# Splitting the experts' weights during the last batch, and one unbroken pipeline of token blocks

## The chip, the cores and the metric

The kernel runs on 1 core of a Trainium2 chip, as one launch. The metric is the device time of that core in microseconds (us), the median of the runs taken. PE is TensorE, DVE is VectorE, ACT is ScalarE, POOL is GpSimd and SP is SyncE, whose queue issues most of the DMAs.

## The reference

One pre-norm transformer layer in float32 on x of 8 batches, 512 tokens, width 128:

```python
x = x + attention(layernorm(x))     # 16 heads of 64, softmax over 512 keys, output projection Wp + bp
x = x + ffn(layernorm(x))
# ffn(x):
xn  = rms_norm(x, scale)
ids = argmin(dist2(xn, centroids))  # one of 8 experts per token
for e in range(8):
    a, g = split(xn @ up_w[e])      # 128 -> 2 x 256
    y = (a * silu(g)) @ down_w[e]   # 256 -> 128
    out = where(ids == e, y, out)
return out + x
```

## The kernel before

**Attention.** The program goes batch by batch (LAST is batch 7), and each batch through 8 stages i, one for each pair of heads. In stage i, PE makes the four pieces of the scores of pair i (`scores(i, u)`, L1043 and L1049) with the maxima of pair i+1 between them (L1032), then the product of probabilities and values of pair i-1 (`attend`, L1060), a piece of the values (L1022 to L1024), and the projections to queries and keys of pair i+2 (L1016 to L1018). ACT makes the exponentials (L1270) and rounds the queries and keys (`high`, L1265). DVE takes maxima (L1394), copies the values (`value_copy`, L1399) and makes the remainders of queries and keys (`low`, L1389). POOL adds up probabilities (L1555, L1559) and scales outputs (L1566). Float32 factors are split in a rounded high part and a remainder, so a product takes three matmuls.

Two waits of PE matter below: `scores(i, 1)` needs the value copy of stage i-1, since it writes over its bank, and `maxima(1)` behind it needs the last `low` of stage i-1, for the same reason.

**Routing.** What chooses an expert for each token of batch b-1, and sends the rows, sorted by expert, to a table in DRAM, runs inside the stages of batch b. For batch 7 it runs inside the block loop.

**Experts.** The sorted rows are worked in 40 blocks of 128 rows (`COUNT`), each of one expert. Blocks 0 to 15 (`EARLY`) hold rows of batches 0 to 6 alone. Where blocks 16 to 39 lie is known only when batch 7 has been routed, by a table that DVE makes (`tables(dve, 1)`). In iteration j of the loop, PE does the up product of block j (L605 to L607), transposes the hidden rows of block j-1 (L583), transposes the input of block j+2 (L576) and does the down product of block j-2 (L623, L626). ACT and DVE follow, block by block, and POOL sends the rows out (L816). Work on batch 7 hangs in this loop as hooks.

**Order.** Each engine runs its own queue in program order. All waits are on semaphores and all places are written by hand.

The weights of the experts are loaded in the stages 0 to 3 of batch 7 (L493). Their high parts (`up_high`, L653) are made by ACT, the remainders (`up_low`, L751) by DVE, both in the stages 6 and 7. The down weights (L498, L658, L757) follow.

## Time and profile before

| what | value |
|---|---|
| median of 3 runs | 984.7 us (982.26 to 994.72) |
| the profiled execution | 984.97 us |
| its span (first to last instruction) | 983.2 us |
| PE busy | 915.2 us (93%) |
| DVE, POOL, ACT busy | 687.0, 663.3, 500.0 us |
| mean granted clock of PE | 0.979 |

The span is what the trace covers, and 1.8 us of the profiled time lie around it. All times of the trace are us from the start of the span. In a timeline a row gives the start, the duration from the first to the last of the instructions put together, the engine, the line, the operation, what it writes and reads, the number of instructions, and in brackets how long the engine had sat idle and for whom. Instructions of an engine overlap a little, so a row's duration is slightly longer than the distance to the next row.

### The profile page before, as it was taken

Reading aid. Unit: us, or ns where it says so; the run is one execution under the profiler, and the core shown is the slowest. Engines: PE = TensorE matmul, PEld = TensorE weight load, DVE = VectorE, ACT = ScalarE, POOL = GpSimd, SP = SyncE. Lnnn points to the kernel's source line nnn. Section 1 sums busy time; section 2 is a strip of 40 time slices with the busy share of each in tenths; the row PEclk is TensorE's granted clock in tenths of the full one; section 3 lists DMA queues with packets and bytes.
Section 4 is the critical chain, followed back from the end, with each engine's and each line's share of the span. In section 5 each row is a group of like instructions: output and inputs, shape, how many; then the busy total and the mean of one; then the engine's idle time right before and its main releaser. Section 6 shows DMA issues by size and latency. Waiting matters only on the chain.

```text
span 983.2 us, 16052 instructions
## 1 busy us (share of the span) xinstructions
PE 915.2 (93%) x5204; PEld 539.6 (55%) x5204; DVE 687.0 (70%) x1126; ACT 500.0 (51%) x796; POOL 663.3 (67%) x414
## 2 busy tenths in 40 slices
PE   4999999999999999999999999999998999798695
PEld 2655545555555555655555555555555555446473
DVE  4685647787578748784878667874787777867674
ACT  3555536655375546643664547454753365525242
POOL 3677666858587658776785858675875768626464
PEclk9999999999999999999999999999998999999797
DMA  4411111101000101111010100010110222232530
GB/s 75 103 41 23 23 24 24 23 23 44 22 22 22 44 1 23 22 38 27 22 22 22 44 22 22 22 44 6 31 26 13 79 60 72 67 78 57 137 94 24
DMA packets 70628, 39.12 MB, mean 40 GB/s; under 512 B 40369, under 2 KB 59957, under 8 KB 70592
## 3 DMA queue, kind: packets, MB, share of 16 engines
q1 hardware_dynamic: 63648, 31.31, 13.7%
q0 software_dynamic: 2816, 6.32, 2.0%
q10 hardware_dynamic: 4128, 1.05, 0.6%
q8 instruction: 19, 0.31, 0.1%
q14 instruction: 17, 0.14, 0.1%
HBM read 29.45 MB, written 9.19 MB: 39 GB/s over the span
## 4 chain that ended last, share of the span: by engine, by line
PE 69%; issue 8%; DVE 8%; POOL 6%; DMA 4%; SPq 3%; ACT 2%; POOLq 0%; DVEq 0%; ACTq 0%
PE W L1060 16%; PE logits L1043 14%; PE W L1086 6%; PE logits L1032 5%; PE logits L1049 4%; PE logits L1070 3%; POOL prob_sums L1559 2%; PE W L1016 2%; PE W L1017 2%; PE W L1018 2%; SPq L954 2%; DMA den<-den_rows 2%; PE logits L1022 2%; PE W L623 2%; DVE negmax L1394 2%
## 5 line engine op out<-in xcount | busy, mean ns | idle before, releaser
L1559 POOL TENSOR_TENSOR prob_sums<-prob_sums,probs 128x1024 f32<-128x1024 f32 x127 | 302.8, 2384 | 12.0
L1270 ACT ACTIVATE probs<-logits 128x1024 f32<-128x1024 f32 x256 | 262.4, 1026 | 73.6 <-PE logits L1049 49.4
L1555 POOL TENSOR_TENSOR prob_sums<-probs 128x1024 f32<-128x1024 f32 x64 | 152.3, 2380 | 211.8 <-ACT probs L1270 208.1
L1394 DVE TENSOR_REDUCE negmax<-logits 128x2 fp32r<-128x1024 f32 x193 | 231.4, 1213 | 55.5 <-PE logits L1032 53.9
L1060 PE MATMUL W<-probs,V 128*64 128x512 f32 x1024 | 234.8, 601 | 0.0
L1043 PE MATMUL logits<-qk 64*128 64x512 f32 x1536 | 228.3, 402 | 4.0 <-DVE qk L1389 3.4
L1043 PEld LDWEIGHTS logits<-qk 64*128 64x128 f32 x1536 | 131.8, 185 | 64.0 <-issue 37.1
L1060 PEld LDWEIGHTS W<-probs,V 128*64 128x64 f32 x1024 | 68.3, 137 | 128.1 <-issue 120.3
L1399 DVE COPY V<-logits 128x512 f32<-128x512 f32 x62 | 42.7, 689 | 132.1 <-PE logits L1024 131.8
L1265 ACT ACTIVATE qk<-W 128x512 fp32r<-128x512 f32 x126 | 75.3, 598 | 94.7 <-PE W L1018 88.5
L1275 ACT ACTIVATE out_T<-W 128x512 f32<-128x512 f32 x62 | 37.1, 598 | 154.8 <-PE W L1060 154.2
L1389 DVE TENSOR_TENSOR qk<-W,qk 128x512 fp32r<-128x512 f32 x126 | 86.8, 691 | 32.7 <-ACT qk L1265 31.7
L1049 PE MATMUL logits<-shift,one_row 64*128 64x512 f32 x512 | 102.9, 397 | 3.7 <-DMA shift<-negmax 3.7
L1032 PE MATMUL logits<-qk 64*128 64x512 f32 x386 | 91.7, 473 | 0.7 <-ACT qk L1265 0.7
L1394 DVE TENSOR_REDUCE negmax<-W 128x2 fp32r<-128x1024 f32 x63 | 77.3, 1226 | 1.3 <-PE W L1032 1.3
L1032 PEld LDWEIGHTS logits<-qk 64*128 64x128 f32 x386 | 59.7, 306 | 32.2 <-ACT probs L1270 24.9
L1566 POOL TENSOR_TENSOR out_T<-out_T,rden_rows 128x1024 f32<-128x1024 f32 x31 | 74.8, 2412 | 3.5 <-DMA rden_rows<-rden_rows_dram 3.5
L1049 PEld LDWEIGHTS logits<-shift,one_row 64*128 64x128 f32 x512 | 48.5, 185 | 16.1 <-DMA shift<-negmax 5.5
L1086 PE MATMUL W<-out_T,wp 128*128 128x512 f32 x128 | 57.1, 598 | 0.0
L1016 PE MATMUL W<-xT_hi,weights 128*128 128x512 f32 x126 | 51.7, 410 | 1.5 <-ACT xT_hi L1252 1.5
L1017 PE MATMUL W<-xT_lo,weights 128*128 128x512 f32 x126 | 50.8, 403 | 0.0
L1018 PE MATMUL W<-xT_hi,weights 128*128 128x512 f32 x126 | 50.7, 402 | 0.0
(199 smaller groups left out, 1139.8 us busy)
## 6 DMA issues: line engine op xcount, KB each, us to landing
rden_rows<-rden_rows_dram SPq DMA_DIRECT2D x62, 256.0 KB, 3.9
probs<-sorted_rows_dram SPq DMA_DIRECT2D x40, 64.5 KB, 1.9
staging<-sorted_rows_dram SPq DMA_DIRECT2D x40, 64.0 KB, 1.8
sorted_rows_dram<-filling SPq DMA_DIRECT2D x16, 128.5 KB, 3.4
x_all<-in_x SPq DMA_DIRECT2D x8, 256.0 KB, 3.9
shift<-negmax SPq DMA_DIRECT2D x128, 2.0 KB, 2.0
den<-den_rows SPq DMA_DIRECT2D x124, 2.0 KB
x_all<-in_up_w SPq DMA_DIRECT2D x6, 256.0 KB, 2.9
```

What stands on the lines that cost most here:

```text
L1032: mm = pe.matmul(out[:, hh, :], hi["q"][own, p % 2, j:512:4], hi["k"][own, p % 2, :], start=True, stop=True)
L1043: pe.matmul(out[:, hh, :], left["k"][own, slot, keys], right["q"][own, slot, :], start=start, stop=False)
L1049: mm = pe.matmul(out[:, hh, :], one_row[own, :], shift[own, slot, :], start=False, stop=True)
L1060: mm = pe.matmul(out[64 * hh:64 * hh + 64, :], V[:, blk, 64 * h:64 * h + 64], probs[:, p % 2, hh, blk, :], start=(blk == 0), stop=(blk == ...
L1086: mm = pe.matmul(out, wp[:, p, :], out_T[:, p, :], start=(p == 0), stop=(p == PAIRS - 1))
L1265: nc.scalar.activation(hi[w][:, p % 2, :], projected(w, head), ACT.Copy).then_inc(s["hi_done"], 1)
L1270: nc.scalar.activation(probs[:, p % 2, :, u, :], logits_area(u)[:, :, :], ACT.Exp, scale=0.125).then_inc(s["exp_done"], 1)
L1389: nc.vector.tensor_tensor(lo[w][:, p % 2, :], projected(w, head), hi[w][:, p % 2, :].bitcast(F32), ALU.subtract).then_inc(s["lo_done"], 1)
L1394: nc.vector.tensor_reduce(negmax[:, p % 2, :, j], maxima_area(j, head)[:, :, :], AX.X, ALU.max, negate=True).then_inc(s["max_done"], 1)
L1555: nc.gpsimd.tensor_tensor(total, probs[:, p % 2, :, 0, :], probs[:, p % 2, :, 1, :], ALU.add).then_inc(s["sums_step"], 1)
L1559: nc.gpsimd.tensor_tensor(total, total, probs[:, p % 2, :, u, :], ALU.add).then_inc(s["sums_step"], 1)
L1566: nc.gpsimd.tensor_tensor(own, own, rden_rows[:, :, :], ALU.mult).then_inc(s["scaled"], 1)
```

## The change

The change does four things.

1. The up weights are split during the stages 0 to 7 of batch 7, one expert after another, with one semaphore for each load. The high parts go to a buffer of their own, and the remainders and the down weights take the places of the attention's weights. In stages 0 to 3 ACT's `up_high(i)` stands at the end of stage i, and DVE's `up_low(i)` stands ahead of the value copy of the same stage. The down weights come in four quarters, loaded in stage 5.
2. Four of the eight pieces of the last output projection go to stage 6 of batch 7, in another bank.
3. The work on batch 7 in the block loop sits in other iterations (hooks), and the block table is made in three parts, in the iterations 9, 10 and 11.
4. The loop runs over all 40 blocks without emptying itself between block 15 and block 16.

```diff
...
-    up_hi = weights[:, 0:NE * sh.F2]
-    up_lo = sb("up_lo", [P, NE * sh.F2], F32R)
-    down_rows = weights[:, NE * sh.F2:2 * NE * sh.F2]
+    up_hi = sb("up_hi", [P, NE * sh.F2], F32R)
+    up_lo = weights[:, NE * sh.F2:2 * NE * sh.F2]
+    down_rows = weights[:, 0:NE * sh.F2]
     down = down_rows.rearrange("f (c s d) -> f c s d", s=2, d=D)
-    HALF = NE * CH // 2
+    QUARTER = NE * CH // 4
...
+    s_up = [sem(f"f_up_in{i}") for i in range(NE)]
+    s_down = [sem(f"f_down_in{i}") for i in range(4)]
+    UP_ORDER = (4, 5, 6, 7, 0, 1, 2, 3)
...
+    def load_up(sp, n):
+        if n == 0:
...
-        sp.dma_start(up_raw(e), dram["up_w"][e]).then_inc(s["up_in"], 16)
-
...
+        sp.dma_start(up_raw(UP_ORDER[n]), dram["up_w"][UP_ORDER[n]]).then_inc(s_up[n], 16)
...
+    def load_down(sp, q):
+
+        sp.wait_ge(s["up_lo_done"], q + 1)
...
-        for j in range(RUN, EARLY):
+        for j in range(RUN, EARLY - 2):
             load_rest(sp, regs[1], j)
...
+        for j in range(EARLY - 2, EARLY):
+            load_rest(sp, regs[1], j)
         sp.wait_ge(s["tables_ready"], 2 * TABLES)
...
         for j in range(COUNT):
-            first, end = phase_of(j)
-            if j == first and first:
-                transpose_block(pe, j)
-                transpose_block(pe, j + 1)
             up(j)
-            if j > first:
-                transpose_hidden(pe, j - 1)
-            if j + 2 < end:
+            if j:
+                transpose_hidden(pe, j - 1, projection_read)
+            if j + 2 < COUNT:
                 transpose_block(pe, j + 2)
-            if j - 2 >= first:
+            if j >= 2:
                 down_product(j - 2)
             if j in hooks:
                 hooks[j]()
-            if j == end - 1:
-                transpose_hidden(pe, j)
+            if j == COUNT - 1:
+                transpose_hidden(pe, j, projection_read)
                 down_product(j - 1)
                 down_product(j)
...
-    def up_high(act, e):
-        act.wait_ge(s["up_in"], 16 * NE)
+    def up_high(act, n):
+        act.wait_ge(s_up[n], 16)
+        e = UP_ORDER[n]
         cols = slice(e * sh.F2, e * sh.F2 + sh.F2)
         nc.scalar.activation(up_hi[:, cols], up_raw(e), ACT.Copy).then_inc(s["up_hi_done"], 1)
...
+    def down_high(act, q):
+        act.wait_ge(s_down[q], 16)
...
-            first, end = phase_of(j)
-            if j == first and first:
-                xb_hi(act, j)
-                xb_hi(act, j + 1)
...
-            if j > first:
+            if j:
                 hidden_hi(j - 1)
-            if j + 2 < end:
+            if j + 2 < COUNT:
                 xb_hi(act, j + 2)
...
-    def tables(dve, phase):
-
...
+    def count_blocks(dve, phase):
+
+        step(dve, nc.vector.tensor_tensor(tokens[:, :], routing.next_row[:, :], routing.region[:, :], ALU.subtract))
...
+        step(dve, nc.vector.tensor_scalar(tokens[:, :], tokens[:, :], 1.0 / P, None, ALU.mult))
+        step(dve, nc.vector.tensor_tensor(over[:, :, :], along_tile(tokens[:, :], bl.TOKEN_TILES),
+                                          across(block_no[:, 1 - phase:1 - phase + bl.TOKEN_TILES], NE),
...
+        step(dve, nc.vector.tensor_reduce(counts, over[:, :, :], AX.X, ALU.add))
+
+    def order_blocks(dve, phase):
...
+        step(dve, nc.vector.tensor_scalar(skip[:, :], counts, -1.0, float(bl.REGION_BLOCKS), ALU.mult, ALU.add))
...
+        step(dve, nc.vector.tensor_tensor(past[:, 0:n, :], along_tile(block_no[:, 0:n], NE), across(behind, n), ALU.is_ge))
+
+    def place_blocks(dve, phase):
...
+        step(dve, nc.vector.tensor_reduce(expert[:, 0:n], past[:, 0:n, :], AX.X, ALU.add))
+        step(dve, nc.vector.tensor_tensor(past[:, 0:n, :], past[:, 0:n, :], across(skip[:, :], n), ALU.mult))
+        step(dve, nc.vector.tensor_scalar(expert[:, 0:n], expert[:, 0:n], float(NE - 1), None, ALU.min))
+        step(dve, nc.vector.tensor_reduce(start_f[:, 0:n], past[:, 0:n, :], AX.X, ALU.add))
...
+    def up_low(dve, n):
+        dve.wait_ge(s["up_hi_done"], n + 1)
+        e = UP_ORDER[n]
...
-            first, end = phase_of(j)
-            if j == first and first:
-                xb_lo(dve, j)
-                xb_lo(dve, j + 1)
...
-                    if last and i == 7:
-                        experts.load_down(sp, 0)
-                        experts.load_down(sp, 1)
+                    if last and i == 5:
+                        for q in range(4):
+                            experts.load_down(sp, q)
...
+                    if last and i == 6:
+                        pe.wait_ge(s["max_done"], 32 * b + 31)
+                        out_project(area[1][:, 1, :], range(4), lambda p: (s["scaled"], 4 * b + 1 + p // 2))
...
-            last_denominators(area[1][:, 1, :], [prob_sums[:, 1], probs[:, 1, :, 3, :]])
+            last_denominators(SIDE2, [prob_sums[:, 1], probs[:, 1, :, 3, :]])
             experts.transpose_block(pe, 0)
             experts.transpose_block(pe, 1)
+            out_project(area[1][:, 1, :], (4, 5), lambda p: (s["scaled"], 4 * LAST + 3))
             pe.wait_ge(*routing.bank_read("places", LAST - 1))
             pe.wait_ge(*routing.bank_read("totals", LAST - 1))
-            out_project(W0, range(6), lambda p: (s["scaled"], 4 * LAST + 1 + p // 2))
             pe.wait_ge(s["last_scaled"], 1)
             attend(W1, 7, LAST)
             experts.products(pe, {
-                0: lambda: out_project(W0, (6, 7), lambda p: (s["last_scaled"], p - 5)),
-                2: lambda: transpose_out(W0, LAST),
-                8: lambda: routing.transpose_rows(pe, W0, LAST),
-                10: lambda: routing.centroid_products(pe, W0, rowT, LAST),
-                12: lambda: routing.places(pe, W0[:, 0:32], W0[:, 64:72], LAST),
-            })
+                0: lambda: out_project(area[1][:, 1, :], (6, 7), lambda p: (s["last_scaled"], p - 5)),
+                1: lambda: transpose_out(W0, LAST),
+                6: lambda: routing.transpose_rows(pe, W0, LAST),
+                8: lambda: routing.centroid_products(pe, W0, rowT, LAST),
+                9: lambda: routing.places(pe, W0[:, 0:32], W0[:, 64:72], LAST),
+            }, (s["proj_copied"], NB))
...
-                    if last and i == 6:
-                        for e in range(4):
-                            experts.up_high(act, e)
...
-                    if last and i == 6:
-                        for e in range(4, 8):
-                            experts.up_high(act, e)
-                    if last and i == 7:
-                        experts.down_high(act, 0)
-                        experts.down_high(act, 1)
+                    if last and i >= 6:
+                        experts.down_high(act, 2 * i - 12)
+                        experts.down_high(act, 2 * i - 11)
                     if not (last and i >= 6):
                         high("q", i + 2, b)
                         high("k", i + 2, b)
+                    if last and i < 4:
+                        experts.up_high(act, i)
+                    elif last and i < 6:
+                        experts.up_high(act, 2 * i - 4)
+                        experts.up_high(act, 2 * i - 3)
...
-                1: lambda: proj_copy(W0, LAST),
-                6: lambda: routing.normalise(act, LAST, TILES * LAST),
-                8: lambda: routing.rows_hi(act, W0, rowT, LAST),
-                9: lambda: routing.squares_r(act, LAST),
+                0: lambda: proj_copy(area[1][:, 1, :], LAST),
+                3: lambda: routing.normalise(act, LAST, TILES * LAST, (1,)),
+                4: lambda: routing.normalise(act, LAST, TILES * LAST, (0,)),
+                6: lambda: routing.rows_hi(act, W0, rowT, LAST),
+                7: lambda: routing.squares_r(act, LAST),
...
-                        for e in range(4, 8):
-                            experts.up_low(dve, e)
+                        experts.up_low(dve, 7)
+                        experts.down_low(dve, 1)
...
-                    if last and i == 6:
-                        for e in range(4):
-                            experts.up_low(dve, e)
+                        experts.count_blocks(dve, 0)
+                        experts.order_blocks(dve, 0)
+                        experts.place_blocks(dve, 0)
...
+                        if last and i in (0, 1, 2, 3, 5):
+                            experts.up_low(dve, i - (i == 5))
+                        if last and i == 6:
+                            experts.up_low(dve, 5)
+                            experts.up_low(dve, 6)
+                            experts.down_low(dve, 0)
...
-                nc.vector.reciprocal(rden_rows[:, pair - 6, :], area[1][:, pair - 6, :]).then_inc(s["last_rden"], 1)
+                nc.vector.reciprocal(rden_rows[:, pair - 6, :], area[1][:, 0, :] if pair == 6 else SIDE2).then_inc(s["last_rden"], 1)
+                if pair == 6:
+                    experts.down_low(dve, 2)
                 if pair == 7:
-                    experts.down_low(dve, 1)
+                    experts.down_low(dve, 3)
                     experts.xb_lo(dve, 0)
                     experts.xb_lo(dve, 1)
...
-                if pair == 6:
-                    experts.down_low(dve, 0)
-
...
-                experts.tables(dve, 1)
+                experts.count_blocks(dve, 1)
...
-                2: add_residual,
-                8: lambda: routing.rows_lo(dve, W0, rowT, LAST),
-                10: choose_experts,
-                12: place_rows,
+                1: add_residual,
+                6: lambda: routing.rows_lo(dve, W0, rowT, LAST),
+                8: choose_experts,
+                9: place_rows,
+                10: lambda: experts.order_blocks(dve, 1),
+                11: lambda: experts.place_blocks(dve, 1),
...
+            routing.inverse_std(pool, LAST)
             experts.rows_out(pool, {
-                0: lambda: routing.inverse_std(pool, LAST),
-                4: lambda: routing.scaled_rows(pool, LAST),
-                5: lambda: routing.residual(pool, LAST, TILES * LAST),
-                10: lambda: routing.send(pool, LAST),
+                1: lambda: routing.scaled_rows(pool, LAST),
+                2: lambda: routing.residual(pool, LAST, TILES * LAST),
+                6: lambda: routing.send(pool, LAST),
             })
```

**DVE, stage 0 of batch 7**, where it stands before the values are copied (`V`) and the queries and keys get their remainders (`qk`). Before:

```order
L1405 RECIPROCAL rden<-den 128x16 [waits scaled,den_in]
L1394 TENSOR_REDUCE negmax<-logits 128x2 [waits mx_done] x2
L1399 COPY V<-logits 128x512 [waits v_done]
L1389 TENSOR_TENSOR qk<-W,qk 128x512 [waits hi_done] x2
L1394 TENSOR_REDUCE negmax<-logits 128x2 [waits mx_done]
```

After the change (the `weights<-x_all,up_hi` row is `up_low(0)`):

```order
L1416 RECIPROCAL rden<-den 128x16 [waits scaled,den_in]
L1405 TENSOR_REDUCE negmax<-logits 128x2 [waits mx_done] x2
L762 TENSOR_TENSOR weights<-x_all,up_hi 128x512 [waits f_up_hi_done]
L1410 COPY V<-logits 128x512 [waits v_done]
L1400 TENSOR_TENSOR qk<-W,qk 128x512 [waits hi_done] x2
L1405 TENSOR_REDUCE negmax<-logits 128x2 [waits mx_done]
```

`up_low(0)` now stands between the maxima and the value copy, and waits for ACT's `up_high(0)`.

**ACT, the end of stage 0 of batch 7**, up to the exponentials of stage 1, after the change:

```order
L1281 ACTIVATE probs<-logits 128x2x512 [waits st_done] x4
L1286 ACTIVATE out_T<-W 128x512 [waits av_done]
L1276 ACTIVATE qk<-W 128x512 [waits qk_done] x2
L657 ACTIVATE up_hi<-x_all 128x512 [waits f_up_in0]
L1281 ACTIVATE probs<-logits 128x2x512 [waits st_done] x4
```

`up_high(0)` stands behind both `high` instructions of the stage (`qk<-W`). Before, the exponentials followed these directly.

**DVE, stages 6 and 7 of batch 7**, from the last maxima to the choice of experts for batch 6 (`chosen`). Before:

```order
L1394 TENSOR_REDUCE negmax<-logits 128x2 [waits mx_done] x2
L751 TENSOR_TENSOR up_lo<-x_all,weights 128x512 [waits f_up_hi_done] x4
L305 TENSOR_REDUCE least<-dist 128x4
L306 TENSOR_TENSOR near<-dist,least 128x32 [waits r_route_step]
L308 TENSOR_TENSOR near<-near,rank 128x32 [waits r_route_step]
L309 TENSOR_REDUCE first<-near 128x4 [waits r_route_step]
L310 TENSOR_TENSOR chosen<-near,first 128x32 [waits r_route_step]
L751 TENSOR_TENSOR up_lo<-x_all,weights 128x512 [waits f_up_hi_done] x2
L751 TENSOR_TENSOR up_lo<-staging,weights 128x512 [waits f_up_hi_done]
L751 TENSOR_TENSOR up_lo<-xn,weights 128x512 [waits f_up_hi_done]
```

After the change:

```order
L1405 TENSOR_REDUCE negmax<-logits 128x2 [waits mx_done] x2
L306 TENSOR_REDUCE least<-dist 128x4
L307 TENSOR_TENSOR near<-dist,least 128x32 [waits r_route_step]
L309 TENSOR_TENSOR near<-near,rank 128x32 [waits r_route_step]
L310 TENSOR_REDUCE first<-near 128x4 [waits r_route_step]
L311 TENSOR_TENSOR chosen<-near,first 128x32 [waits r_route_step]
L762 TENSOR_TENSOR weights<-x_all,up_hi 128x512 [waits f_up_hi_done] x2
L768 TENSOR_TENSOR weights<-x_all,weights 128x4x128 [waits f_down_hi_done]
L762 TENSOR_TENSOR weights<-x_all,up_hi 128x512 [waits f_up_hi_done]
L768 TENSOR_TENSOR weights<-x_all,weights 128x4x128 [waits f_down_hi_done]
L336 TENSOR_TENSOR place<-W,next_row 128x32 [waits r_place_done]
L338 TENSOR_TENSOR mine<-place,chosen 128x32 [waits r_place_step]
```

The choice comes first now, and the splits (three of up, two of down) follow it.

**PE, the border between block 15 and block 16.** Before, from the last two down products to the up product of block 16:

```order
L623 MATMUL W<-weights,qk 128x256
L623 ISA [waits f_result_ready,f_act_lo_done]
L623 MATMUL W<-weights,qk 128x256
L626 MATMUL W<-weights,qk 128x128
L626 ISA
L626 MATMUL W<-weights,qk 128x128
L623 MATMUL W<-weights,qk 128x256
L576 MATMUL logits<-ident,staging 128x128 [waits f_xbT_lo_done,f_xb0]
L576 MATMUL logits<-ident,staging 128x128 [waits f_xbT_lo_done,f_xb1]
L598 TENSOR_LOAD up_at [waits f_tables_ready]
L593 ISA [waits f_act_done,f_xbT_lo_done]
L605 MATMUL logits<-weights,qk 128x512
```

After the change, block 16 is transposed (`f_xb0`) inside iteration 14:

```order
L614 MATMUL logits<-up_hi,qk 128x512
L590 MATMUL logits<-ident,prob_sums 128x128 [waits f_act_lo_done,f_act_done]
L590 MATMUL logits<-ident,prob_sums 128x128
L581 MATMUL logits<-ident,staging 128x128 [waits f_xbT_lo_done,f_xb0]
L630 ISA [waits f_result_ready,f_act_lo_done]
L630 MATMUL W<-weights,qk 128x256
L633 MATMUL W<-weights,qk 128x128
L633 ISA
L633 MATMUL W<-weights,qk 128x128
L630 MATMUL W<-weights,qk 128x256
```

The two down products and the two transposes that stood alone between the blocks have gone, and the input of block 16 is waited for two iterations earlier than its up product.

## Rows read from the trace of the kernel before

**Rows 1.** Timeline of PE: ends of waits, first ups of blocks 0, 18, 39.

```profile
211.84 0.47 PE L1022 MATMUL logits<-weights,xT_hi 128*128 128x512 f32 x1 [2.14 <-issue]
...
849.63 0.50 PE L1049 MATMUL logits<-shift,one_row 64*128 64x512 f32 x2 [1.44 <-DMA shift<-negmax]
...
858.72 0.21 PE L320 MATMUL W<-chosen,earlier 128*128 128x32 bf16 x1 [5.35 <-DVE chosen L310]
...
867.34 5.32 PE L1086 MATMUL W<-out_T,wp 128*128 128x512 f32 x12
...
876.17 0.50 PE L605 MATMUL logits<-weights,qk 128*128 x1
...
915.05 0.69 PE L583 MATMUL logits<-ident,prob_sums 128*128 128x128 f32 x2 [5.04 <-DVE prob_sums L786]
...
927.76 0.48 PE L605 MATMUL logits<-weights,qk 128*128 x1
...
967.71 0.40 PE L605 MATMUL logits<-weights,qk 128*128 x1
```

**Rows 2.** Window: start:end, length, busy of each engine, PEclk, DMA share, GB/s.

```profile
858.70:863.00 4.30, 4.28 (x18) 1.53 (x20) 4.20 (x10) 0.00 (x0) 0.43 (x2) 0.53 0.13 39
```

**Rows 3.** Timeline of ACT, batch 7: `high`, later exponentials and denominators.

```profile
770.13 1.30 ACT L1265 ACTIVATE qk<-W 128x512 fp32r<-128x512 f32 x2 [0.99 <-PE W L1018]
...
788.27 1.30 ACT L1265 ACTIVATE qk<-W 128x512 fp32r<-128x512 f32 x2 [0.99 <-PE W L1018]
...
800.94 1.30 ACT L1265 ACTIVATE qk<-W 128x512 fp32r<-128x512 f32 x2 [0.99 <-PE W L1018]
...
812.02 1.30 ACT L1265 ACTIVATE qk<-W 128x512 fp32r<-128x512 f32 x2 [0.99 <-PE W L1018]
...
826.97 4.52 ACT L1270 ACTIVATE probs<-logits 128x1024 f32<-128x1024 f32 x4 [0.53 <-PE logits L1049]
...
838.63 0.60 ACT L1281 ACTIVATE den_rows<-logits 128x512 f32<-128x512 f32 x1 [0.49 <-PE logits L1070]
```

**Rows 4.** Timeline of PE, batch 7: the second scores of stages 1 to 4.

```profile
771.99 0.86 PE L1043 MATMUL logits<-qk 64*128 64x512 f32 x6
...
791.13 0.85 PE L1043 MATMUL logits<-qk 64*128 64x512 f32 x6
...
802.79 0.86 PE L1043 MATMUL logits<-qk 64*128 64x512 f32 x6
...
815.34 0.85 PE L1043 MATMUL logits<-qk 64*128 64x512 f32 x6
```

**Rows 5.** Timeline of POOL, batch 7, stages 0 and 2.

```profile
768.13 4.93 POOL L1559 TENSOR_TENSOR prob_sums<-prob_sums,probs 128x1024 f32<-128x1024 f32 x2
...
801.24 1.67 POOL L227 TENSOR_TENSOR rstd<-varps,power 128x8 f32<-128x8 f32 x1 [0.44 <-DVE varps L221]
```

**Rows 6.** Timeline of DVE: stages 0, 6 and 7 of batch 7.

```profile
769.44 0.69 DVE L1399 COPY V<-logits 128x512 f32<-128x512 f32 x1 [2.49 <-PE logits L1024]
...
845.30 10.44 DVE L751 TENSOR_TENSOR up_lo<-x_all,weights 128x512 fp32r<-128x512 f32 x4
...
855.87 2.12 DVE L306 TENSOR_TENSOR near<-dist,least 128x32 f32<-128x32 f32 x1
...
859.78 0.68 DVE L751 TENSOR_TENSOR up_lo<-staging,weights 128x512 fp32r<-128x512 f32 x1
...
861.83 3.36 DVE L1495 RECIPROCAL rden_rows<-logits 128x512 f32<-128x512 f32 x1
```

**Rows 7.** Timeline of DVE: row numbers of batch 7, end of the table.

```profile
908.90 0.17 DVE L342 CAST row_of<-row_f 128x4 int32<-128x4 f32 x1
...
914.49 0.36 DVE L740 TENSOR_SCALAR start<-start_f 128x24 int32<-128x24 f32 x1
```

**Rows 8.** Timeline of SP: the first loads of blocks 16 and on.

```profile
920.43 4.73 SPq L518 DMA_DIRECT2D staging<-sorted_rows_dram  x8
```

**Rows 9.** DMA issues of the page: operation, count, KB each, us to landing.

```profile
staging<-sorted_rows_dram SPq DMA_DIRECT2D x40, 64.0 KB, 1.8
```

114 lines of the change are left out of this document (50 added, 64 removed).

## The prediction

> **What bounds the kernel now.** I read the table of engines first: PE is busy for 93% of the span, so what counts is where PE waits and where it runs at the lower clock. The timeline of PE shows it dense through the batches and open only at the end. The waits over 1 us from batch 7's stage 6 on are three: 1.44 us for a row of maxima, 5.35 us for the choice of experts (`chosen`), 5.04 us for DVE while it makes the block table [rows 1]. After the second, PE's windows show a granted clock of 0.53, so 4.30 us go by for 2.3 us of work at full speed [rows 2]. The chain of waits ends on PE and its partners in the block loop, so each us that PE gets back there is a us of the end, and each new wait of PE ahead of it is a us lost.
>
> Why `chosen` was late: DVE had four remainders of the up weights ahead of it, 10.44 us for four, 2.6 us each, where the same operation alone takes 0.68 us [rows 6]. A sum of POOL takes 2.5 us (4.93 us for two) [rows 5]. So a DVE operation that reads two operands in SBUF can be held up for one running operation of POOL. The choice itself shows the same, 2.12 us for 128x32 elements [rows 6].
>
> **Part 1, the splits inside the stages 0 to 5: +6.8 us.** The value copy of stages 0 to 3 now stands behind `up_low(i)`, this waits for `up_high(i)`, and that stands behind the two `high` of ACT. Behind the waiting DVE instruction stand the value copy and the two `low`, and PE waits for these in the next stage: for the copy with `scores(i+1, 1)`, for the second `low` with `maxima(1)`. From the start of the two `high`, the copy's end comes 1.30 (both `high`) + 0.6 (`up_high`, the size of one of them) + 0.68 (`up_low`) + 0.65 (the copy) = 3.25 us later [rows 3, 6]. Against the start of the second scores [rows 4]:
> - stage 0 to 1: 770.13 + 3.25 = 773.4. POOL's sum runs until 773.06, and `up_low` could start at 772.0 only, so 1.0 us comes on top: 774.4. PE wanted to start at 771.99: 2.4 us.
> - stage 1 to 2: 788.27 + 3.25 = 791.5 against 791.13: 0.4 us.
> - stage 2 to 3: 800.94 + 3.25 = 804.2 against 802.79: 1.4 us.
> - stage 3 to 4: 812.02 + 3.25 = 815.3 against 815.34: nothing, 0.1 us with the rounding.
>
> The two `low` then take 1.3 us, where PE's scores take 0.9 us, so `maxima(1)` waits 0.4 us more each time: 2.8 + 0.8 + 1.8 + 0.5 = 5.9 us. Stage 4 has two `up_high` (1.2 us) in a gap of 0.53 us before the exponentials, and PE waits for the first of these: 0.6 us. In stage 5 they push the denominators' copy by 0.7 us, of which PE feels 0.3 us [rows 3]. `up_low(4)` in stage 5 finds its high part ready and lies in a gap. The sum is 6.8 us.
>
> Bounds: without POOL's 1.0 us it is 5.8 us. At the other end POOL is first in stage 2 as well (its short operation ends at 802.9 and a sum-sized one follows [rows 5]), 2.4 us more, and PE's clock falls after the two longest waits, 2.0 us each by [rows 2], so 13.2 us. I take no fall, since after 2.14 us of idle time at 211.84 the next matmul took 0.47 us, no longer than block 0's first up, 0.50 us, which followed no wait [rows 1]. The loads themselves are where they were. The four loads of the down weights move to stage 5 on SP, where they stand behind the row of maxima and ahead of the denominators' loads, and I cost them at nothing.
>
> The Trainium skill (TensorE: Matmul & The Clock Gate, Part 1: The HAM clock gate) says that the throttled state is the default and that sustained activity releases it, and the trace agrees with the granted clock of the stretch that follows the wait of 5.35 us, 0.53 [rows 2] being nearly all at 1.2 GHz.
>
> **Part 2, the end of the attention: -7.1 us.** The choice is now ahead of the splits, so `chosen` comes about 3.1 us after 845.3, before PE asks for it. Four pieces of the output projection, 4/6 of 5.32 us = 3.5 us [rows 1], go into the place where the 1.44 us of wait was. They are the same work in the same stretch, so PE's side wins 1.44 + 5.35 + 2.0 (clock) = 8.8 us, and block 0 could start at 867.4 instead of 876.17. DVE's side is later: 845.3 + 3.1 (choice) + five splits + place of rows (0.9 us, with one held operation 2.7) and then two reciprocals of 3.36 us, two splits, one product and the first `xb_lo`, 3.36 + 0.65 + 0.65 + 3.36 + 0.65 + 0.25 = 8.9 us. Of the five splits I count three held (2.6 us each) and two free (0.65 us), since POOL stands idle a while for the exponentials that the projection delays: 9.1 us. The sum gives 869.1, so 7.1 us are won. Bounds: 8.8 us by PE's side. With all five splits and one more of the small operations held, DVE comes to 875.4, and 0.8 us are won.
>
> **Part 3, the loop: -4.7 us.** From block 0's first up (876.17) to block 18's (927.76) go 51.6 us. A bare iteration takes 1.90 us: (967.71 - 927.76) / 21 [rows 1]. The row numbers of batch 7 were ready at 909.07 [rows 7], 32.9 us after block 0, in iteration 12. Now they stand in iteration 9, three iterations of some 2.4 us earlier (32.9 us over 13 or 14 iterations with their hooks): 25.6 us. The first load of block 16 was issued 11.4 us after them, at 920.43 [rows 8], when POOL's four sends had landed, not when the table was done (914.85 [rows 7]). It takes some 1.9 us to land [rows 9]. The sends and the fills are the same, so block 16 can be transposed 13.5 us after the row numbers. DVE is no later: the table's other 5.8 us and three iterations, 5.8 + 5.7 = 11.5 us. The transpose stands in iteration 14, and behind it stand one down product (some 0.7 us, four matmuls) and iterations 15, 16 and 17: block 18 starts at 25.6 + 13.5 + 0.7 + 5.7 = 45.5 us, 6.1 us less than 51.6. From this I take 1.4 us for a lower clock: the table's three parts make three short waits for PE, and then one of 2 us. Half of the price in [rows 2] and a little is my choice. Result: 4.7 us.
>
> Bounds: nothing, where the load comes 5 us later. Up to 10 us, where neither data nor clock costs anything. What moves within the first iterations (residual one iteration earlier, the normalisation in two parts of 4 instead of 8 instructions) changes who is late, DVE in iteration 2, ACT in iterations 3 to 5, by less than 1 us in both directions, and I take nothing. After block 18 nothing is changed.
>
> **Sum.** 6.8 - 7.1 - 4.7 = -5.0 us against the profiled execution's 984.97 us (span 983.2 us, 1.8 us around it): **980.0 us**. The median of the runs shown is 984.7 us, 0.3 us below that execution, which changes nothing.
>
> **The rivals.**
> - *DVE is held by POOL each time (17%).* It ends slower than before. The splits in the stages 6 and 7 all fall into POOL's sums, so part 2 wins 0.8 us instead of 7.1, and in stage 2 the split waits for POOL's scaling, 2.4 us. 980.0 + 6.3 + 2.4 = 988.7 us. It decides from 5 us of such time on, which is two or three operations held more than I count. For it: 2.6 us each, four times in a row [rows 6]. Against it: POOL has gaps while it waits for exponentials.
> - *The loop pays in full (20%).* The loads come as DVE is done (11.5 us, not 13.5) and the clock stays up: 3.4 us more, 976.6 us. For it: block 16's loads no longer compete with an emptied loop's burst. Against it: the sends took 11.4 us.
> - *Block 16 is late (13%).* SP must issue the row loads of blocks 14 and 15 ahead of block 16's, and block 15's waits for the output of block 7, which POOL issues behind the four sends. If this lands 5 us late, the pipeline is stopped as long as emptying it took: 984.7 us, no change.
> - *The waits of part 1 don't reach PE (5%).* Then 973.2 us. Only a different order than the one shown would do that.
>
> The remaining 45% are the forecast, between about 977 and 983 us.
>
> The Trainium skill (SBUF — State Buffer, SBUF: two separate sides) calls what DVE and GpSimd share an exclusive lock that the one that starts first holds for its whole instruction while the other fully blocks. It speaks against putting a two-operand subtraction of DVE into each stage where POOL is summing. By that rule the first rival is the likelier the more POOL is busy, and the trace agrees with 2.6 us against 0.68 us.
>
> **Range and chances.** The range takes in the rivals on both sides up to the point where about a fifth is left out: 973 to 988 us. A change of less than 2% (19.7 us) is about what can't be told from none here. Beyond it lie below 965.3 us only all bounds at once (4%), above 1004.7 us only something not seen in the rows (3%), and 93% lie within.
>
> **What would show it.** Right: the value copies in stages 0 to 3 stand behind a wait of DVE for ACT's `up_high`, and PE shows waits of 2.4, 0.4 and 1.4 us before the second scores of stages 1, 2 and 3. The wait of 5.35 us is gone and block 0's first up comes at about 876 again, the two first parts having cancelled. No empty stretch at block 16, but one wait of some 2 us for its data in iteration 14, and block 18 at about 922. Wrong: PE dense through stages 1 to 4 (part 1), block 0 after 880 (part 2), block 16's transposed input more than 4 us after PE asks for it (part 3).

## The result and the profile after

The changed kernel took 981.6 us in the median, the kernel before 985.9 us beside it on the same chip: a ratio of 0.9946, 95% interval 0.9921 to 0.9971. So it is faster by 0.5%, which is within 2%. The forecast was 980.0 us. Its profiled execution has a span of 979.5 us, 3.7 us less than before.

Single executions of either kernel differ by 1 to 2%, and by chip as well, and the traces of e0, e2 and e7 below are of such long executions (spans of 992.3, 990.9 and 995.8 us), so a few us are better read in a stretch of the trace that leaves out the batches 0 to 6. I use five marks of PE: the first scores of stage 0 of batch 7, those of stage 6, block 0's first up, block 18's first up, and the end. Before, they stand at 759.65, 838.43, 876.17, 927.76 and 983.2 us, and from the first to the last go 223.55 us. After, it is 218.55 us: 5.0 us less, which is the forecast's sum. The 1.3 us between this and the difference of the spans lie ahead of batch 7, in code that is the same.

Timeline of PE in the changed kernel (start, length, engine, line, operation, what it waited for), at the places of [rows 1] and [rows 4]:

```profile
775.67 0.97 PE L1051 MATMUL logits<-qk 64*128 64x512 f32 x6 [2.15 <-DVE V L1410]
795.78 0.97 PE L1051 MATMUL logits<-qk 64*128 64x512 f32 x6 [0.34 <-DVE V L1410]
809.19 0.96 PE L1051 MATMUL logits<-qk 64*128 64x512 f32 x6 [1.18 <-DVE V L1410]
822.20 0.96 PE L1051 MATMUL logits<-qk 64*128 64x512 f32 x6 [0.27 <-DVE V L1410]
...
854.99 3.70 PE L1094 MATMUL logits<-out_T,wp 128*128 128x512 f32 x8
858.62 0.96 PE L1051 MATMUL logits<-qk 64*128 64x512 f32 x6
...
863.00 0.19 PE L321 MATMUL W<-chosen,earlier 128*128 128x32 bf16 x1
...
875.69 0.49 PE L612 MATMUL logits<-up_hi,qk 128*128 x1 [0.24 <-DVE qk L773]
...
916.94 0.47 PE L581 MATMUL logits<-ident,staging 128*128 128x128 f32 x1 [3.20 <-DMA staging<-sorted_rows_dram]
```

The four new waits before the second scores are 2.15, 0.34, 1.18 and 0.27 us, where 2.4, 0.4, 1.4 and 0.1 us were forecast. At 858.62 and 863.00 nothing stands in brackets: the waits of 1.44 and 5.35 us are gone. Block 0 starts 0.5 us earlier than before, although the first part had made PE late. The wait of 5.04 us for DVE, which was making the block table, has given way to one of 3.20 us, which is for data of block 16.

The timeline of DVE shows what PE waited for in stage 1, and how the end of the attention runs now (compare [rows 6]):

```profile
773.85 1.16 DVE L762 TENSOR_TENSOR weights<-x_all,up_hi 128x512 fp32r<-128x512 f32 x1 [5.41 <-ACT up_hi L657]
774.93 0.68 DVE L1410 COPY V<-logits 128x512 f32<-128x512 f32 x1
...
855.13 2.02 DVE L311 TENSOR_TENSOR chosen<-near,first 128x32 bf16<-128x32 f32 x1
857.08 1.28 DVE L762 TENSOR_TENSOR weights<-x_all,up_hi 128x512 fp32r<-128x512 f32 x2
858.28 0.68 DVE L768 TENSOR_TENSOR weights<-x_all,weights 128x512 fp32r<-128x512 f32 x1
858.88 2.88 DVE L762 TENSOR_TENSOR weights<-x_all,up_hi 128x512 fp32r<-128x512 f32 x1
861.69 0.68 DVE L768 TENSOR_TENSOR weights<-x_all,weights 128x512 fp32r<-128x512 f32 x1
```

DVE waits 5.41 us for ACT's `up_hi`, and the value copy stands behind it. Of the five splits before `mine` and the reciprocals, one is held (2.88 us) and four are free. POOL's timeline at this place shows why:

```profile
852.25 4.86 POOL L1576 TENSOR_TENSOR prob_sums<-prob_sums,probs 128x1024 f32<-128x1024 f32 x2
858.82 2.40 POOL L1583 TENSOR_TENSOR out_T<-out_T,rden_rows 128x1024 f32<-128x1024 f32 x1 [1.71 <-DMA rden_rows<-rden_rows_dram]
```

POOL stood idle from 857.11 to 858.82 us, waiting for a DMA, and in this gap DVE began the first three splits. The fourth came 0.06 us behind the start of POOL's scaling and ended 0.5 us after it.

In the loop the waits of SP's queue, from 900 to 916 us, name what held the loads of block 16 (us in total, times, longest), and its timeline shows them:

```profile
SPq L528 <- DMA out_x<-probs: 6.3, 1, 6.3
```

```profile
901.89 4.78 SPq L556 DMA_DIRECT2D sorted_rows_dram<-filling  x8
906.92 7.25 SPq L528 DMA_DIRECT2D probs<-sorted_rows_dram  x2
915.09 4.10 SPq L521 DMA_DIRECT2D staging<-sorted_rows_dram  x7
```

L528 is `load_rest` of blocks 14 and 15. Between these two SP waited 6.3 us for the output of block 7. POOL issues it behind the four sends, as its timeline shows, and only then come the loads of blocks 16 and on (L521), though the table had been done at 909.35:

```profile
905.57 0.97 POOL L354 DMA_INDIRECT sorted_rows_dram<-rows,row_of  x1 [0.30 <-issue]
906.57 0.20 POOL L821 TENSOR_TENSOR hold<-power 128x1 f32<-128x1 f32 x1
906.93 1.01 POOL L823 DMA_INDIRECT out_x<-probs  x1 [0.16 <-POOL hold L821]
```

And the windows (start:end, length, busy time of PE, PEld, DVE, ACT, POOL, granted clock, DMA share, GB/s) show PE at the lower level, 1.2 GHz, over four blocks, where DVE and then the data hold it:

```profile
905.00:909.00 4.00, 3.43 (x12) 2.19 (x10) 3.74 (x14) 0.94 (x3) 3.33 (x6) 0.50 1.10 207
909.00:913.00 4.00, 3.67 (x12) 2.41 (x11) 2.95 (x11) 0.94 (x3) 2.93 (x6) 0.50 0.81 136
913.00:917.00 4.00, 0.80 (x4) 0.29 (x2) 0.79 (x2) 0.75 (x2) 1.01 (x2) 0.50 0.20 54
917.00:921.00 4.00, 4.00 (x15) 3.47 (x16) 1.59 (x6) 1.20 (x4) 1.18 (x2) 0.50 0.54 114
```

### The profile page after: what moved, and what is told of

It is laid out like the page before. It is cut to its first block, busy times and chain, and to the rows that moved or that the text cites. A ratio compares the mean times of both kernels' runs of the same rounds, so it can differ in the third digit from the quotient of the medians.

```text
span 979.5 us, 16063 instructions
## 1 busy us (share of the span) xinstructions
PE 918.0 (94%) x5204; PEld 539.6 (55%) x5204; DVE 680.9 (70%) x1128; ACT 500.2 (51%) x798; POOL 662.9 (68%) x414
## 4 chain that ended last, share of the span: by engine, by line
PE 73%; issue 7%; DVE 5%; DMA 5%; POOL 5%; ACT 3%; SPq 2%; POOLq 0%; DVEq 0%; ACTq 0%
PE W L1068 18%; PE logits L1051 15%; PE logits L1040 5%; PE W L1094 5%; PE logits L1057 5%; PE logits L1078 3%; PE W L1024 3%; PE W L1026 2%; PE W L1025 2%; PE logits L1030 2%; POOL prob_sums L1576 2%; DMA den<-den_rows 1%; SPq L962 1%; PE W L1040 1%; PE W L630 1%
## 5 line engine op out<-in xcount | busy, mean ns | idle before, releaser
L1405 DVE TENSOR_REDUCE negmax<-logits 128x2 fp32r<-128x1024 f32 x193 | 231.2, 1213 | 54.8 <-PE logits L1040 53.3
L1051 PE MATMUL logits<-qk 64*128 64x512 f32 x1536 | 231.3, 406 | 8.2 <-DVE V L1410 4.6
L1051 PEld LDWEIGHTS logits<-qk 64*128 64x128 f32 x1536 | 133.9, 187 | 70.1 <-issue 38.2
L1040 PE MATMUL logits<-qk 64*128 64x512 f32 x386 | 92.3, 476 | 0.7 <-ACT qk L1276 0.7
L1040 PEld LDWEIGHTS logits<-qk 64*128 64x128 f32 x386 | 59.8, 306 | 31.4 <-ACT probs L1281 24.3
L1094 PE MATMUL W<-out_T,wp 128*128 128x512 f32 x112 | 49.9, 599 | 0.0
```

The lines of the kernel that those rows point to most:

```text
L1040: mm = pe.matmul(out[:, hh, :], hi["q"][own, p % 2, j:512:4], hi["k"][own, p % 2, :], start=True, stop=True)
L1051: pe.matmul(out[:, hh, :], left["k"][own, slot, keys], right["q"][own, slot, :], start=start, stop=False)
L1094: mm = pe.matmul(out, wp[:, p, :], out_T[:, p, :], start=(p == 0), stop=(p == PAIRS - 1))
L1405: nc.vector.tensor_reduce(negmax[:, p % 2, :, j], maxima_area(j, head)[:, :, :], AX.X, ALU.max, negate=True).then_inc(s["max_done"], 1)
```

## The experiments

All of them compute the whole reference. The five pieces of the stretch, in us, by the marks above, from one trace each:

| kernel | stage 0 to 6 | to block 0 | to block 18 | to the end | sum |
|---|---|---|---|---|---|
| before | 78.8 | 37.7 | 51.6 | 55.4 | 223.6 |
| changed | 85.1 | 29.6 | 49.4 | 54.4 | 218.6 |
| changed, again (e0) | 85.0 | 29.6 | 48.8 | 54.3 | 217.7 |
| changed, third (e8) | 86.2 | 29.6 | 48.9 | 54.5 | 219.1 |
| splits a stage later (e1) | 80.7 | 29.6 | 48.2 | 55.0 | 213.4 |
| both moved (e2) | 80.4 | 29.6 | 47.2 | 54.7 | 211.8 |
| both moved, again (e9) | 79.9 | 29.6 | 47.1 | 54.3 | 210.9 |
| all three (e10) | 80.1 | 29.6 | 46.1 | 54.3 | 210.0 |
| loop emptied (e3) | 86.3 | 29.6 | 50.6 | 55.0 | 221.5 |
| PE kept busy (e4) | 85.2 | 29.6 | 47.9 | 54.4 | 217.0 |
| choice behind splits (e5) | 86.1 | 30.3 | 48.9 | 54.3 | 219.6 |
| projection at the end (e6) | 85.2 | 33.3 | 48.8 | 54.4 | 221.7 |
| row load behind (e7) | 85.2 | 29.6 | 46.0 | 54.8 | 215.6 |

**e0 and e8, the changed kernel again.** No edit. Expected:

> The changed kernel as it is, timed beside the others of this series and profiled once more. In its first profiled execution the stretch from the first scores of batch 7's stage 0 to the end took 218.55 us, with four waits of PE before the second scores of stages 1 to 4 (2.15, 0.34, 1.18 and 0.27 us), block 0's first product 24.3 us after the last attend of stage 7's predecessor, and 49.4 us from block 0 to block 18. If these are properties of the program, each comes again within 0.5 us; if the wait of 3.2 us before the transpose of block 16 is an accident of one execution, it is gone.

> The changed kernel once more, so that the two below can be compared with it on the same chip. From the first scores of stage 0 of the last batch to the end it took 218.6 and 217.7 us, 217.0 to 219.6 with one small edit each. If the stretch is a property of the program, it comes out at 217 to 219 us again, whatever the whole kernel takes.

Measured: the stretch takes 217.7 and 219.1 us, the waits in stages 1 to 4 are 1.64, 0.33, 1.18, 0.27 and 2.13, 0.33, 1.18, 0.26 us, and the wait for block 16's data is there again (2.38 and 2.88 us). The loads of block 16 go out 13.5 and 13.8 us behind the row numbers. The ratio to the kernel before is 0.9931 (0.9905 to 0.9956) in e0 and 0.9896 (0.9835 to 0.9957) in e8. The first wait (1.64 us in e0) and the loop (48.8 us) missed the 0.5 us that e0 was to keep within, by little. So the pieces up to stage 6 and to block 18 are properties of the program within about 1 us, and a difference above that in the table can be read. The piece from stage 6 to block 0 is steadier: 29.6 us in all ten traces whose program there is the changed one's. The most that varies is stage 1, see the last section.

**e1, the splits a stage later.**

```diff
-                        if last and i in (0, 1, 2, 3, 5):
-                            experts.up_low(dve, i - (i == 5))
+                        if last and 1 <= i <= 5:
+                            experts.up_low(dve, i - 1)
```

> Each split of stages 0 to 3 of the last batch is one stage later, so that every stage from 1 to 5 has one split, whose cut by ScalarE is a stage old when VectorE comes to it. Theory: the 6.5 us that the splits added in stages 0 to 5 are VectorE's waits for ScalarE's cut, carried on to PE; with the cut done, a split takes 0.69 us in a place where VectorE waits for the value projection anyway, PE's waits of 2.15, 0.34, 1.18 and 0.27 us before the second scores shrink to 0.3 us or less each, and the kernel is 5 to 6 us faster than the changed one. Rival: it is the splits' own time while POOL holds VectorE (2 us each rather than 0.69), and then PE still waits about 1 us in each stage and only some 3 us come back. Second rival: the waits of PE are covered by ScalarE's exponentials and nothing comes back.

Measured: 974.3 us in the median, ratio 0.9869 (0.9827 to 0.9911), and 80.7 us rather than 85.0 to 86.2 to stage 6: 4.3 to 5.5 us are back, where 5 to 6 us were expected. Only one of the waits before second scores is left, 0.54 us, and that is for ACT's exponentials. DVE's splits in the stages 2 to 5:

```profile
788.59 0.69 DVE L762 TENSOR_TENSOR weights<-x_all,up_hi 128x512 fp32r<-128x512 f32 x1
...
803.19 0.69 DVE L762 TENSOR_TENSOR weights<-x_all,up_hi 128x512 fp32r<-128x512 f32 x1
...
810.21 0.74 DVE L762 TENSOR_TENSOR weights<-staging,up_hi 128x512 fp32r<-128x512 f32 x1
...
824.30 1.52 DVE L762 TENSOR_TENSOR weights<-xn,up_hi 128x512 fp32r<-128x512 f32 x1
```

None waits for ACT any more, and only the last is held, by 0.8 us. So the theory holds: part 1's price was the wait for ACT's `up_high`, carried through DVE to PE. The rival that POOL's hold makes the price is out, and so is the one in which ACT covers it. Some 1.1 to 1.9 us of part 1 stay (79.9 to 80.7 us in the four kernels with this edit, 78.8 us before). In e9 a piece of it can be named: before the denominators of stage 4, PE waits 0.93 us for POOL's sum, where it waited 0.40 us before. Another 0.4 us lie in stage 5 (13.1 us in the changed kernel and in e9, 12.7 us before).

```profile
812.30 1.06 PE L1078 MATMUL logits<-prob_sums,ones 128*32 128x512 f32 x8 [0.93 <-POOL prob_sums L1576]
```

The same in the kernel before:

```profile
813.08 1.06 PE L1070 MATMUL logits<-prob_sums,ones 128*32 128x512 f32 x8 [0.40 <-POOL prob_sums L1559]
```

I haven't tested why POOL's sum is later.

**e2, e9 and e7, the row load of block 15 moved.** e2 and e9 have e1's edit too, e7 has this one alone:

```diff
-        for j in range(EARLY - 2, EARLY):
-            load_rest(sp, regs[1], j)
+        load_rest(sp, regs[1], EARLY - 2)
...
         for j in range(EARLY, EARLY + RUN):
             load_x(sp, regs[0], j)
+        load_rest(sp, regs[1], EARLY - 1)
```

> The splits a stage later, and SyncE's load of the rest of block 15's rows behind the eight loads of blocks 16 to 23. Theory: the wait of SyncE for the output of block 7, which POOL sends behind the four sends of the rows, is what holds the loads of blocks 16 to 23 (6.3 us); without it they go out once the table stands, some 5 us earlier, the transpose of block 16 waits less than 0.5 us rather than 3.2, and with the higher clock of PE 2 to 4 us come back in the loop, beside the 5 to 6 us of the splits: 7 to 10 us faster than the changed kernel. Rival: the loads of block 16 wait for the four sends to land, however they are issued, and the loop gives 1 us or less back: 5 to 7 us in all.

> The splits a stage later and the row load of block 15 behind the loads of blocks 16 to 23, for the second time. The two edits gave 4.6 us in stages 0 to 5 and 1.6 to 3.4 us in the loop, by the traces: this stretch should take 210 to 212.5 us, and the kernel 6 to 8 us less than the changed one on the same chip, a ratio to the kernel before near 0.987. Rival: what the traces show in this stretch is paid back elsewhere in the program, and the kernel is within 3 us of the changed one.

> Only SyncE's load of the rest of block 15's rows is moved, behind the eight loads of blocks 16 to 23; the splits as changed. With the splits moved too, the loads of block 16 went 12.2 us behind the row numbers rather than 14.2, now held by the landing of the four sends, and the loop took 47.2 us from block 0 to block 18. Theory: the same here, 12 to 12.5 us and 47 to 48 us against 49.4 and 48.8 of the changed kernel. Rival: that gain belonged to the other edit or to the lower clock's chance beginning, and the loop takes 48.5 to 49.5.

Measured in e7: the loop takes 46.0 us to block 18, 2.8 to 3.4 us less, and less than the 47 to 48 us of its theory. The row numbers were ready at 920.15 us, the first load of block 16 went out at 931.62 us, 11.5 us later (14.2, 13.5 and 13.8 us in the three traces of the changed kernel), and PE waited 0.57 us for it rather than 3.20 us. The waits of SP's queue from 915 to 945 us, and that load:

```profile
SPq L553 <- DVE next_row_int L715: 3.0, 1, 3.0
SPq L511 <- DVE start L750: 2.8, 1, 2.8
SPq L360 <- DMA sorted_rows_dram<-rows,row_of: 2.1, 1, 2.1
SPq L528 <- DMA out_x<-probs: 1.7, 2, 0.9
```

```profile
931.62 4.71 SPq L521 DMA_DIRECT2D staging<-sorted_rows_dram  x8
```

The 6.3 us for an output are gone from in front of these loads. Now it is the table (L511) and then the landing of the four sends (L360) that release them, as it was before the change. With both edits the loop takes 47.2 and 47.1 us, 1.0 to 1.1 us less than e1. The edit is the same, but two things around it are not. In e2 and e9 the first load of block 16 went out 12.2 and 11.7 us behind the row numbers, and PE waited 1.17 and 0.61 us for it. And PE's clock differs: over the 12 us from 920 to 932 us it is 0.50 in e2, and over those from 923 to 935 us 0.57, 0.90 and 0.50 in e7; between 40 and 44 us after block 0, where block 16 and the next are worked, it is 0.50 in e9 and 0.74 in e7. So 1.0 to 3.4 us is its worth, the upper half of which rests on the one trace of e7. Of e2's two accounts neither holds whole. Its theory had the loads go out some 5 us earlier, as soon as the table stands, and PE wait less than 0.5 us; they go out about 2 us earlier, since the landing of the sends is what holds them next, as the rival said. The rival's 1 us or less in the loop is what e2 and e9 show against e1 (1.0 and 1.1 us), and e7 shows more.

As kernels: e2 0.9895 (0.9849 to 0.9941), e9 0.9865 (0.9809 to 0.9922). By the stretch both edits together gain 6 to 8 us on the changed kernel (218.6, 217.7, 219.1 against 211.8, 210.9). In the series of e9 the medians are 977.4 and 984.2 us, 6.9 us apart. Whether e9 is faster than e1, whole kernels don't tell.

**e3, the loop emptied at block 16 again**, with the routing's steps at their old places and the row loads of blocks 14 and 15 ahead of the fills:

```diff
         for j in range(COUNT):
+            first, end = PHASES[j >= EARLY]
+            if j == first and first:
+                transpose_block(pe, j)
+                transpose_block(pe, j + 1)
             up(j)
-            if j:
+            if j > first:
                 transpose_hidden(pe, j - 1, projection_read)
-            if j + 2 < COUNT:
+            if j + 2 < end:
                 transpose_block(pe, j + 2)
...
-                6: lambda: routing.transpose_rows(pe, W0, LAST),
-                8: lambda: routing.centroid_products(pe, W0, rowT, LAST),
-                9: lambda: routing.places(pe, W0[:, 0:32], W0[:, 64:72], LAST),
+                8: lambda: routing.transpose_rows(pe, W0, LAST),
+                10: lambda: routing.centroid_products(pe, W0, rowT, LAST),
+                12: lambda: routing.places(pe, W0[:, 0:32], W0[:, 64:72], LAST),
...
```

> The changed kernel with the loop of blocks as it was before: emptied at block 16, the routing's steps at their old places in it; the changes in the attention stay. The trace of the changed kernel gives the loop 2.2 us from block 0 to block 18 and 1.0 us behind; by these this kernel is 2 to 3 us slower than the changed one. By the forecast's price for the loop it would be 4.7 us slower. Rival: the pipeline that isn't emptied buys nothing, since the steps of the routing take the time in either order: within 1 us of the changed kernel.

Measured: 982.4 against 979.6 us in the same series (the intervals of the two ratios, 0.9922 to 0.9989 and 0.9905 to 0.9956, overlap), and the two pieces of the loop take 105.6 us against 103.8, 103.1 and 103.4. So the pipeline that isn't emptied, with its earlier steps, is worth 1.8 to 2.5 us, not 4.7. Against e7, in which no row load stands in front of block 16's, the emptied loop costs 4.6 us up to block 18 (50.6 against 46.0 us), and against e2 and e9 it costs 3.4 and 3.5 us. PE's long wait for the table is back:

```profile
913.07 0.69 PE L588 MATMUL logits<-ident,prob_sums 128*128 128x128 f32 x2 [4.85 <-DVE prob_sums L803]
```

The kernel before took 107.0 us there, another 1.4 us. Its row numbers came 32.9 us after block 0, in e3 they come 31.5 us after it. What brought them earlier is not tested.

**e4, PE kept busy in its waits** by products that nobody reads:

```diff
             up(j)
+            if EARLY - 5 <= j < EARLY - 2:
+                for _ in range(4):
+                    pe.transpose(turn[j % 2][:, P:2 * P], ident[:, :], ident[:, :])
...
+            if j == EARLY - 2:
+                for _ in range(12):
+                    pe.transpose(turn[j % 2][:, P:2 * P], ident[:, :], ident[:, :])
             if j + 2 < COUNT:
                 transpose_block(pe, j + 2)
```

> Products that nobody reads are added on PE where it waits in the loop: four transposes of the identity behind the up product of blocks 11 to 13, twelve ahead of the transpose of block 16. In the two traces of the changed kernel the granted clock is 0.50 from block 12 to block 17, and block 0 to block 18 takes 49.4 and 48.8 us. Theory: the clock falls because PE is idle in the waits of blocks 11 to 13, and costs about 2 us; filled up, the clock stays at 1.00 over blocks 12 to 17, an up product there takes 0.40 rather than 0.63 us, and block 0 to block 18 takes 47 to 48 us. Rival: the stretch waits for VectorE and for the data of block 16 at either clock, so the clock rises and the stretch takes the same 49 us within 0.5. Second rival: the added work does not raise the clock and costs its own time, 1 to 3 us.

Measured: 47.9 us to block 18, 0.8 to 1.4 us less than in the three traces of the changed kernel. The windows of the stretch that had 0.50 in the changed kernel:

```profile
912.00:916.00 4.00, 2.89 (x17) 2.02 (x17) 3.69 (x16) 1.28 (x5) 3.06 (x5) 1.00 0.99 247
916.00:920.00 4.00, 2.39 (x14) 1.75 (x14) 3.76 (x16) 1.14 (x5) 3.51 (x6) 1.00 1.16 179
920.00:924.00 4.00, 2.94 (x21) 2.54 (x21) 2.07 (x7) 0.66 (x2) 2.43 (x5) 1.00 0.36 86
924.00:928.00 4.00, 2.51 (x14) 2.01 (x14) 1.15 (x4) 0.98 (x4) 0.53 (x2) 0.90 0.35 89
```

The granted clock stays at 1.00 (2.4 GHz) until block 16, and the wait for its data is as long as before, 2.43 us, behind 1.47 us of added products. So the lower clock costs about 1 us here, and the late data the rest. It is a small difference for one trace. What speaks for it is e1, whose loop is the changed kernel's: there the clock was still 1.00 in the 4 us from 900 to 904 us, 29 to 33 us after block 0, where it had been 0.50 in the changed kernel, and the loop took 48.2 us.

**e10, all three edits.**

> Both edits and the products nobody reads, which keep PE busy in blocks 11 to 14. With the data of block 16 about 2 us earlier, the lower clock is what is left of the loop's delay: it cost about 1 us beside the late data. Theory: block 0 to block 18 takes 45 to 46 us (47.2 with both edits alone, 46.0 with the row load moved alone), and the stretch 209.5 to 211.5 us. Rival: with the data early, the added work lies on PE's path and costs up to its own 1.5 us ahead of block 16: 47 to 48 us.

Measured: the loop 46.1 us, the stretch 210.0 us, the shortest of all. As a kernel it is at 0.9882 (0.9822 to 0.9941), which can't be told from e9. The loop is at the upper edge of the theory's 45 to 46 us, the rival's 47 to 48 us are out. The clock is 1.00 over the 26 us from 890 to 916 us, and the wait for block 16's data 1.14 us. But e7 has 46.0 us without the added products, so what they are worth once the row load has moved can't be told from chance.

**e5, the choice of experts behind the three splits of stage 6.**

```diff
-                        if i == 6:
+                        if i == 6 and not last:
                             routing.choose(dve, b - 1)
...
                             experts.down_low(dve, 0)
+                            routing.choose(dve, b - 1)
```

> In stage 6 of the last batch the choice of the experts stands behind the three splits, where the change put it ahead of them. Theory: VectorE is what the attention's end waits for, so PE waits for the chosen experts at its places product again, by the three splits' own time: some 4 us at 0.7 to 2.9 us a split, and the stretch from the first scores of stage 6 to block 0's first product becomes 31 to 34 us (29.6 in both traces of the changed kernel). Rival: only the order of waits changes, since the same work of VectorE has to be done ahead of the reciprocals, and block 0 comes at the same time within 0.5 us.

Measured: 30.3 us from stage 6 to block 0, 0.7 us more. That is neither value. PE does not wait for `chosen`, since the four pieces of projection in stage 6 make it ask later. It waits 0.85 us for DVE's last but one `out_T`: DVE's first long reciprocal starts 21.7 us after stage 6's first scores, 21.0 us in the changed kernel. So the order of choice and splits is worth 0.7 us. The wait of 5.35 us stays away even so: `chosen` was ready 20.2 us after stage 6's first scores before the change, and is ready after 15.6 us in e5, behind the three splits. Before the change PE would have made the places product 14.9 us after them (858.72 less 5.35 us), and now it comes to it after 16.9 us. Most of the wait is thus gone because DVE does less ahead of the choice and is held less (three splits in 4.3 us, where four took 10.44 us): five of the eight up splits have left this place, at part 1's price. This is read from the traces; no run puts the five splits back.

**e6, the first four pieces of the projection at the end again.**

```diff
-                    if last and i == 6:
-                        pe.wait_ge(s["max_done"], 32 * b + 31)
-                        out_project(area[1][:, 1, :], range(4), lambda p: (s["scaled"], 4 * b + 1 + p // 2))
...
-            out_project(area[1][:, 1, :], (4, 5), lambda p: (s["scaled"], 4 * LAST + 3))
+            pe.wait_ge(s["max_done"], 32 * LAST + 31)
+            out_project(area[1][:, 1, :], range(6), lambda p: (s["scaled"], 4 * LAST + 1 + p // 2))
```

> The output projection of the first four heads' pairs stands at the end of the attention again, with that of the next two, where the change put it into stage 6; all else as changed. Theory: in stage 6 it filled a wait of PE (1.44 us before), so the wait of some 1.4 us comes back and the stretch from stage 6's first scores to block 0's first product takes 29.6 plus about 1.4 us, more only if PE is what block 0 waits for. Rival: block 0 waits for VectorE's second reciprocals, PE has 1 to 2 us to spare there, and the stretch stays at 29.6 us within 0.5.

Measured: 33.3 us, 3.7 us more, over twice the theory's 1.4 us. PE's timeline:

```profile
853.39 0.50 PE L1057 MATMUL logits<-shift,one_row 64*128 64x512 f32 x2 [2.68 <-DMA shift<-negmax]
...
855.01 1.65 PE L1051 MATMUL logits<-qk 64*128 64x512 f32 x6 [0.18 <-ACT probs L1279]
...
865.28 5.32 PE L1094 MATMUL logits<-out_T,wp 128*128 128x512 f32 x12
870.53 3.65 PE L1068 MATMUL W<-probs,V 128*64 128x512 f32 x16
```

The wait that the projection had filled is 2.68 us, not 1.44. SP sends the row of maxima behind the denominators' rows, 8.7 us after stage 6's first scores (849.53 us), where it was 7.6 us (845.99 us), since DVE's reciprocal waited 1.62 us for its denominators rather than 0.63 us. Behind it the scores run at 1.2 GHz (1.65 us for six, 0.96 us at the same place in the changed kernel). Neither was in the theory. DVE's side is as it was (its first two `xb_lo` end 29.9 us after stage 6's first scores, 29.7 us in the changed kernel). So PE and DVE come out at about the same time in the changed kernel: e5 makes DVE late, e6 makes PE late.

## Why the prediction was right, and where it was not

The time (981.6 us against 980.0 us) and the sum in the stretch came as forecast. Four terms make up the sum, and their misses cancelled.

- **Part 1, +6.8 us.** Measured 6.4 us up to stage 6 (85.14 against 78.78 us). The mechanism is shown by e1: DVE waits for ACT's `up_high`, PE for the copy behind it. The four waits came within 0.25 us each, and the stages 1 to 5 grew by 2.9, 0.9, 1.4, 0.8 and 0.4 us, where 2.8, 0.8, 1.8, 1.1 and 0.3 us were forecast. In stage 0 the split was held by POOL's sum (769.55 + 4.91 us) for 0.5 us (1.16 against 0.69 us), and in the next three not at all (0.69 us each): in the stages 1 and 3 POOL stood idle, and in stage 2 the split (807.84) began 0.07 us ahead of POOL's scaling (807.91). The trace agrees with the Trainium skill (SBUF — State Buffer, SBUF: two separate sides), by which the one that starts first goes through and the other is blocked. The upper bound of 13.2 us, with a hold in stage 2 and a fall of the clock, did not come. That the clock did not fall was chance: it fell in three of eight traces with this wait, and stage 1 took 1.0 us more (see the last section).
- **Part 2, -7.1 us.** Measured -8.1 us. The term that was mis-sized is the count of held splits: I took three held and two free, 9.1 us, and there was one held, 5.3 us, since POOL's wait for a DMA left DVE a gap. Other steps took some of that back: DVE came to the choice 1.2 us later behind stage 6's first scores (8.1 against 6.9 us), the place of the rows cost 3.7 us where I had 2.7, and ahead of it DVE waited 1.0 us for PE's places product. The rival "DVE is held by POOL each time" did not happen. PE's side, which was forecast to be ready 1.7 us ahead of DVE's (867.4 against 869.1), came out level with it: block 0 started 29.6 us after stage 6's first scores, of which only 0.24 us were a wait for DVE. Put behind the old 838.43 this makes 867.8 for PE alone.
- **Part 3, -4.7 us.** Measured -2.2 us to block 18 (-2.8 and -2.7 us in e0 and e8). **This is the step that missed most.** The row numbers came 25.2 us after block 0 as forecast (25.6 us), but the loads of block 16 went out 14.2 us after them, not 11.4 us, and the block could be transposed after 16.1 us, not 13.5 us (11.4 us and the 1.8 us of [rows 9] make 13.2 us; the 13.5 us were rounded up). I had taken the 11.4 us from a trace in which nothing but the sends held these loads, though the change puts a row load ahead of them that waits for an output behind the same sends. I had seen this and made it a rival, with 5 us and a chance of 13%. It happened, at 2 to 2.8 us (13.5 to 14.2 us in three traces). With the row load moved it is as the step had it: 11.5 us and a loop of 46.0 us in e7, 12.2 and 11.7 us and 47.2 and 47.1 us in e2 and e9 (46.9 us forecast). The term for the clock was 1.4 us, my choice more than a reading; e4 gives 0.8 to 1.4 us.
- **Behind block 18, nothing.** Measured -1.0 us (55.4 to 54.4 us, 54.3 and 54.5 us again), and 55.0 us in e3. I had taken it for unchanged code. Most of it comes with the emptied loop: from block 18 to block 21 PE takes 6.2 us before and 6.1 us in e3, and 5.4 us in the changed kernel and its other traces. The last 0.3 us lie behind block 39's up product (5.3 us before, 4.95 us after), and e1 and e7, with the same end as the changed kernel, have 5.3 us again, so they are chance.

Measured less forecast, the four are -0.4, -1.0, +2.5 and -1.0 us: 0.1 us in the sum. So the total owes its closeness to luck, terms that cancelled; the loop's alone would have put it off by 2.5 us, still inside the range.

## What to carry to other kernels

When work is spread over stages to fill gaps, put each piece a stage behind the operation that feeds it: the same splits in the same gaps cost 6.4 us when they waited for a fresh input and 1.1 to 1.9 us one stage later. When a queue's loads are moved forward, list what every instruction ahead of them in that queue waits for, and behind what on the issuing engine that stands; one row load in front of eight others cost 1 to 3 us here. And an edit of a pipeline where two engines finish together has to be priced on both, with the clock that a new wait brings.
